# Last layer norm of a decoder layer: the sum of two expert results on TensorE, loads from two queues, part of beta on GpSimd

### Which function is being tuned?

```python
x = _layernorm(x + _attn(x, x, x, ..., True), ln1_g, ln1_b)            # self attention
x = _layernorm(x + _attn(x, encoder_output, encoder_output, ...), ln2_g, ln2_b)
x = _layernorm(x + _moe(x, router_w, router_b, e_w1, e_b1, e_w2, e_b2), ln3_g, ln3_b)

def _layernorm(x, g, b):
    m = x.mean(-1, keepdims=True)
    v = ((x - m) ** 2).mean(-1, keepdims=True)
    return (x - m) / jnp.sqrt(v + 1e-05) * g + b
# x: (16, 128, 128) float32; _moe sends each token to 2 of 8 experts and adds the two weighted outputs
```

### What was edited?

TensorE adds the two choices of a quarter: two products with the identity, accumulated in one PSUM bank for each quarter. Mean, variance and normalisation read the bank. SyncE loads the first choice of all quarters and ScalarE's queue the second. Ahead of the sums, TensorE runs 28 products of two constant bf16 tiles with 512 columns each, into a bank that nobody reads. Beta of the first two quarters is added by GpSimd, and VectorE's order is written out anew, with the four measures ahead of nearly everything else. The load of `b1_rows` counts on the semaphore of four other early loads, whose waits go from 64 to 80.

```diff
+        WARM = 28
+        BY_POOL = 2
...
+        def load_results(eng, c):
+            for n in range(SLOTS - AHEAD, SLOTS):
+                scattered(eng, n)
+            src = results[c * T_ALL:(c + 1) * T_ALL, :].rearrange("(p b) d -> p b d", p=P)
+            for q in range(TAIL):
+                eng.dma_start(yy[c][:, TN * q:TN * q + TN, :], src[:, TN * q:TN * q + TN, :]).then_inc(s_yy[q], 16)
+        def sum_bank(q):
+            return bank[q][:, :].rearrange("p (b d) -> p b d", b=TN)
...
@@ block.sync
-            for n in range(SLOTS - AHEAD, SLOTS):
-                scattered(sp, n)
+            load_results(sp, 0)
             for q in range(TAIL):
-                for c in range(TOPK):
-                    src = results[c * T_ALL:(c + 1) * T_ALL, :].rearrange("(p b) d -> p b d", p=P)
-                    sp.dma_start(yy[c][:, TN * q:TN * q + TN, :], src[:, TN * q:TN * q + TN, :]).then_inc(s_yy[q], 16)
-            for q in range(TAIL):
-                sp.wait_ge(s_o3, TN * (q + 1))
+                if q < BY_POOL:
+                    sp.wait_ge(s_o3_pool, q + 1)
+                else:
+                    sp.wait_ge(s_o3, q - BY_POOL + 1)
                 sp.dma_start(out[TN * q:TN * q + TN].rearrange("b p d -> p b d"), o3[:, TN * q:TN * q + TN, :]).then_inc(s_out, 16)
...
@@ block.tensor
+            take(ACT_BANK)
+            for _ in range(WARM):
+                pe.matmul(bank[ACT_BANK][:, :], ones_bf[:, :], causal_bf[:, :].rearrange("q (o n) -> q o n", o=1).to_broadcast([P, J, P]), start=True, stop=True)
+            for q in range(TAIL):
+                take(q)
+                pe.wait_ge(s_yy[q], 32)
+                t = slice(TN * q, TN * q + TN)
+                for c in range(TOPK):
+                    ins = pe.matmul(sum_bank(q), ident, yy[c][:, t, :], start=(c == 0), stop=(c == TOPK - 1))
+                ins.then_inc(s_y3, 1)
...
@@ block.scalar
+            load_results(act, 1)
             for q in range(TAIL):
...
-                    act.activation(y3[:, b, :], y3[:, b, :], ACT.Identity, bias=off3[:, b:b + 1], scale=rs3[:, b:b + 1]).then_inc(s_xn3, 1)
+                    act.activation(y3[:, b, :], sum_bank(q)[:, b - TN * q, :], ACT.Identity, bias=off3[:, b:b + 1], scale=rs3[:, b:b + 1]).then_inc(s_xn3, 1)
...
@@ block.vector
-            def add_and_measure(q):
-                t = slice(TN * q, TN * q + TN)
-                dve.wait_ge(s_yy[q], 32)
-                dve.tensor_tensor(y3[:, t, :], yy[0][:, t, :], yy[1][:, t, :], ALU.add).then_inc(s_y3, 1)
+            def measure(q):
                 dve.wait_ge(s_y3, q + 1)
                 for b in range(TN * q, TN * q + TN):
-                    dve.bn_stats(bs3[:, b, 0:6], y3[:, b, :]).then_inc(s_bs3, 1)
+                    dve.bn_stats(bs3[:, b, 0:6], sum_bank(q)[:, b - TN * q, :]).then_inc(s_bs3, 1)
...
-            for q in range(TAIL + 2):
-                if q < TAIL:
-                    add_and_measure(q)
-                if 1 <= q <= TAIL:
-                    offset(q - 1)
-                if q >= 2:
-                    times_gamma(q - 2)
-                    plus_beta(q - 2)
+            measure(0)
+            measure(1)
+            offset(0)
+            measure(2)
+            offset(1)
+            measure(3)
+            times_gamma(0)
+            offset(2)
+            times_gamma(1)
+            offset(3)
+            times_gamma(2)
+            plus_beta(2)
+            times_gamma(3)
+            plus_beta(3)
@@ block.gpsimd, behind deviation(0) to deviation(3)
+            def plus_beta(q):
+                t = slice(TN * q, TN * q + TN)
+                pool.wait_ge(s_g3, q + 1)
+                pool.tensor_tensor(o3[:, t, :], y3[:, t, :], beta3[:, :].rearrange("q (o d) -> q o d", o=1).to_broadcast([P, TN, D]), ALU.add).then_inc(s_o3_pool, 1)
+            for q in range(BY_POOL):
+                plus_beta(q)
```

More of the change, by code:

```diff
@@ L263, in build @@
             sb(f"tb_square{n}", [1, a, b]) for n, (a, b) in enumerate(((EXPERTS, T_ALL // P), (E9, EXPERTS), (LATE, EXPERTS), (LATE, E9), (LATE, E9))))
-        s_table, s_weights, s_counts, s_b1, s_b1_rows = sem("table"), sem("expert_weights"), sem("counts"), sem("b1"), sem("b1_rows")
+        s_table, s_weights, s_counts, s_b1 = sem("table"), sem("expert_weights"), sem("counts"), sem("b1")
         slot_expert_i, slot_row_i = sb("slot_expert", [1, SLOTS], I32), sb("slot_row", [1, SLOTS], I32)
@@ L288, in build @@
         s_yy = [sem(f"yy{q}") for q in range(TAIL)]
-        s_off3, s_y3, s_bs3, s_ba3, s_rs3, s_xn3, s_g3, s_o3 = (sem("t_" + n) for n in "off3 y3 bs3 ba3 rs3 xn3 g3 o3".split())
+        s_off3, s_y3, s_bs3, s_ba3, s_rs3, s_xn3, s_g3, s_o3, s_o3_pool = (sem("t_" + n) for n in "off3 y3 bs3 ba3 rs3 xn3 g3 o3 o3_pool".split())
         s_out, s_spread0, s_pool_ones = sem("s_out"), sem("s_spread0"), sem("pool_ones")
@@ L639, in load_late @@
                 sp.dma_start(rows_sb[:, :, :], rows_of_results).then_inc(s_late, 16)
-                sp.dma_start(b1_rows[:, :], moe["b1"].rearrange("e (c f) -> (e c) f", c=FC)).then_inc(s_b1_rows, 16)
+                sp.dma_start(b1_rows[:, :], moe["b1"].rearrange("e (c f) -> (e c) f", c=FC)).then_inc(s_late, 16)
                 sp.wait_ge(s_pool_ones, 2)
@@ L855, in route @@
                 if not after_pair(p):
-                    pe.wait_ge(s_late, 64)
+                    pe.wait_ge(s_late, 80)
                 pe.wait_ge(CA.s_x1, p * 2 + 2)
@@ L890, in bias_columns @@
             def bias_columns(k, n, u):
-                pe.wait_ge(s_b1_rows, 16)
+                pe.wait_ge(s_late, 80)
                 take(ACT_BANK)
@@ L1197, in gate @@
                 if not after_pair(p):
-                    dve.wait_ge(s_late, 64)
+                    dve.wait_ge(s_late, 80)
                 half = slice(2 * (p % 2), 2 * (p % 2) + 2)
@@ L1372, in plus_beta @@
                 dve.wait_ge(s_g3, q + 1)
-                dve.tensor_tensor(o3[:, t, :], y3[:, t, :], beta3[:, :].rearrange("q (o d) -> q o d", o=1).to_broadcast([P, TN, D]), ALU.add).then_inc(s_o3, TN)
-            for q in range(TAIL + 2):
-                if q < TAIL:
-                    add_and_measure(q)
-                if 1 <= q <= TAIL:
-                    offset(q - 1)
-                if q >= 2:
-                    times_gamma(q - 2)
-                    plus_beta(q - 2)
+                dve.tensor_tensor(o3[:, t, :], y3[:, t, :], beta3[:, :].rearrange("q (o d) -> q o d", o=1).to_broadcast([P, TN, D]), ALU.add).then_inc(s_o3, 1)
+            measure(0)
[12 more added lines that the diff above has]
+            plus_beta(3)
         @block.gpsimd
```

### What did one profiled run look like?

The page is one execution under the profiler, slowest core; times in us unless marked ns, Lnnn a source line. Parts: engine busy times, 40 slices in busy tenths (PEclk is TensorE's granted clock), DMA queues, the critical chain, the costliest instruction groups (busy, mean ns, idle before and its releaser), DMA issues. The chain is left out here.

```text
span 394.1 us, 8753 instructions
## 1 busy us (share of the span) xinstructions
PE 315.6 (80%) x2244; PEld 237.2 (60%) x2244; DVE 252.0 (64%) x822; ACT 225.5 (57%) x562; POOL 183.3 (47%) x260
## 2 busy tenths in 40 slices
PE   2679899999999797998789868689867569999400
PEld 1537576776777565764555534487757569999400
DVE  7161847668678855689568687267657745666266
ACT  4227487676967554966555634468755525555223
POOL 9404343254651475534563637304356375555431
PEclk9878999999999788999999968899998988999855
DMA  6552333246372434261456638141270033211063
GB/s 206 133 166 62 75 75 89 71 101 169 73 191 59 95 105 142 67 156 59 111 149 194 196 110 250 39 93 30 71 238 27 17 90 88 73 44 32 12 207 106
DMA packets 35046, 42.09 MB, mean 107 GB/s; under 512 B 5818, under 2 KB 26159, under 8 KB 35000
## 3 DMA queue, kind: packets, MB, share of 16 engines
q1 hardware_dynamic: 32728, 37.31, 35.3%
q0 software_dynamic: 2272, 4.24, 3.4%
HBM read 13.66 MB, written 14.79 MB: 72 GB/s over the span
## 5 line engine op out<-in xcount | busy, mean ns | idle before, releaser
L1404 POOL TENSOR_SCALAR_AFFINE_SELECT sa_pt<-sa_pt 128x512 f32<-128x512 f32 x64 | 38.6, 639 | 56.0 <-ACT sa_pt L1008 55.5
L1064 ACT ACTIVATE sa_us<-bank,expert_b 128x128 f32<-128x128 f32 x156 | 44.9, 372 | 30.6 <-PE bank L911 28.8
L1441 POOL DMA_INDIRECT results<-sa_us,sa_pt x39 | 40.7, 1043 | 31.8 <-DVE sa_us L1339 26.7
L924 PE MATMUL bank<-sa_over_qm,sa_us 128*128 x312 | 43.8, 285 | 8.0 <-DVE yb L1337 3.5
L1137 DVE TENSOR_REDUCE sa_nm<-bank 128x4 f32<-128x512 f32 x64 | 41.1, 682 | 9.1 <-PE bank L797 8.8
L911 PE MATMUL bank<-xsT,sa_pt 128*128 128x128 f32 x312 | 45.2, 294 | 1.1 <-DVE sa_pt L1327 1.0
L924 PEld LDWEIGHTS bank<-sa_over_qm,sa_us 128*128 128x128 f32 x312 | 39.0, 196 | 11.1 <-issue 11.1
L1436 POOL DMA_INDIRECT dispatched<-r_sent,r_row x32 | 31.4, 981 | 29.9 <-issue 19.3
L911 PEld LDWEIGHTS bank<-xsT,sa_pt 128*128 128x128 f32 x312 | 41.4, 208 | 3.2 <-DVE xsT L1326 1.2
L1008 ACT ACTIVATE ca_pt<-bank 77x512 f32<-77x512 f32 x64 | 34.6, 588 | 11.3 <-PE bank L817 11.1
L1008 ACT ACTIVATE sa_pt<-bank 128x512 f32<-128x512 f32 x64 | 34.5, 597 | 5.1 <-PE bank L817 3.7
(11 more groups left out here) (214 smaller groups left out, 753.1 us busy)
## 6 DMA issues: line engine op xcount, KB each, us to landing
dispatched<-filler SPq DMA_DIRECT2D x17, 520.0 KB, 5.2
sa_km<-sa_ku SPq DMA_DIRECT2D x32, 128.0 KB, 2.4
sa_qm<-sa_qu SPq DMA_DIRECT2D x32, 96.0 KB
ca_qm<-ca_qu SPq DMA_DIRECT2D x32, 96.0 KB
sa_pt<-dispatched SPq DMA_DIRECT2D x39, 65.0 KB, 1.8
ca_km<-ca_ku SPq DMA_DIRECT2D x32, 77.0 KB, 2.1
sa_over_km<-in_e_w SPq DMA_DIRECT2D x1, 2048.0 KB, 11.1
sa_pt<-results SPq DMA_DIRECT2D x8, 256.0 KB, 4.4
```

Of the source, the lines that this page charges most:

```text
L924: ins = pe.matmul(bank[b][:, 0:D], hid[n % 2][:, c, :], w2[:, bass.ds(expert, 1), c, :].rearrange("f o d -> f (o d)"), start=(c == 0), sto ...
L1064: act.activation(hid[n % 2][:, c, :], bank[b][:, P * (c if n < EARLY else c % 2):][:, 0:P], ACT.Gelu, bias=b1[:, bass.ds(expert * FC + c, ...
L1404: pool.affine_select(out=blockg, in_=blockg, compare_op=ALU.is_ge, fill=0.0, base=0, pattern=[[0, J], [1, P]], channel_multiplier=-1).then ...
L1441: pool.indirect_dma_start(out=results, out_offset=bass.IndirectOffsetOnAxis(ap=xs[n % RING][:, P:P + 1].bitcast(I32), axis=0), in_=ys[n % ...
```

### How long did it take before?

| what | value |
|---|---|
| time, median of 3 runs | 393.96 us |
| the profiled execution: its own time, and its span | 396.04 us, 394.1 us |
| busy share of the span: PE, DVE, ACT, POOL | 80%, 64%, 57%, 47% |
| DMA engines and bytes moved, mean over the span | 107 GB/s |
| granted TensorE clock, 366 to 373 us and 373 to 377 us of the span | 0.93, 0.50 |
| VectorE busy, 377 to 391 us of the span | 12.45 us of 14 |
| bytes moved by DMA from 373 to 377 us and from 377 to 382 us | 198 and 261 GB/s |

### What happened to the run time?

New time over old: 1.0076, so slower.

The kernel became slower: 396.48 us (median of 7 runs, 394.45 to 399.45) against 393.93 us (7 runs), a ratio of 1.0076 with a 95% interval from 1.0039 to 1.0114, or about 3.0 us. Every ratio is against runs of the kernel before made beside it (7 here; 29, of median 394.33 us, or 19, of 394.83 us, in the experiments) and leaves out executions more than 1.5% above the fastest of their kernel. The profiled execution of after took 394.45 us with a span of 392.7 us, and it was the quickest of its kernel; that of before, 396.04 us and 394.1 us, was slower than all seven runs of its kernel. The two spans therefore say the opposite of the times, and they differ mostly ahead of the change: the first load of the tail was issued at 367.62 us of the span after and at 373.05 before.

A forecast was written before the change was run, and what follows sets the result against it. The prediction took loads, then VectorE, to bound the tail; 0.3 us gained by the last root and about 0.8 us from quarters landing earlier gave 1.1 us in all, so 392.9 us, range 391.0 to 396.2.

The forecast's parts named there:

- VectorE bound the tail and would lose 4.1 us of work: In the tail, VectorE binds after the loads, busy 12.45 of 14 us; four sums and two betas of 0.69 us leave it.
- TensorE's sums stand in series: In the tail, TensorE's sums take 1.78 us a quarter and replace shorter ones in series, so only 0.3 us is gained.
- the quarters would land 0.8 us earlier by two queues: At the tail's loads, two queues halve the 3.65 us of issue; the quarters land about 0.8 us earlier.
- nearly the same chain would follow the last root: Behind the last quarter's root on GpSimd, at 387.6 us for 387.9 before: offset, ScalarE, gamma, beta, store, nearly as before.
- the clock holds: On TensorE ahead of the sums, constant products of about 6 us keep full clock until the loads; sums end at 384.8 us.
- the strongest way to slower: In TensorE's sums, if the clock falls, a quarter takes 3.56 us, sums end at 391.3, the kernel takes about 399.8 us.
- beta on GpSimd (1.9 us a quarter) would only crowd the last stores: In the tail, GpSimd's beta takes 1.9 us a quarter; its two stores crowd the last two, which limits more gain.

### Why was the prediction wrong?

The measured outcome has two causes, of nearly the same size in the traces, and both were shown. **TensorE's sums ran partly at half clock**: in the traced execution their eight products (16 records) took 8.81 us where 7.10 us were needed, 1.7 us. With 37 constant products for 28 and nothing else altered, the clock stayed whole in the trace and the kernel took 0.9997 (0.9968 to 1.0026) of the time before, where the change took 1.0076 (1.0039 to 1.0114). **Beta on GpSimd cost about 2 us**: with 37 products and the clock whole, the tail (from the issue of the first load of the results to the end) was 23.4 us with beta of two quarters on GpSimd and 21.5 us without; put into the old kernel with nothing else but the moved load of `b1_rows`, it made that 1.0052 (1.0017 to 1.0088) times as long. The times of the two kernels with 37 products, 0.9997 with it and 0.9979 without, are too close to show it.

The prediction was 392.9 us, 1.1 us faster, in a range of 391.0 to 396.2 us; 396.48 us was measured, by the ratio 3.0 us slower. The two costs, 1.7 and 1.9 us, which its sum put at nothing, are most of these 4.1 us.

*That VectorE bound the tail and would lose 4.1 us of work, but that TensorE's sums stand in series.* This held. A quarter's sum at full clock was put at 1.78 us from the expert products' rate and took 1.77 us (four quarters in 7.10 us), against 0.69 us on VectorE.

*That the quarters would land 0.8 us earlier by two queues, and the end come 0.8 us earlier with them.* The landing was right for the last quarter: 8.7 us behind the first issue, and 8.4 to 8.9 over the four traces with two queues, for 9.5 before and 9.5 to 10.3 over the three with one. But the first quarter came later, 4.4 us for 4.0 (4.4 to 4.5 for 3.9 to 4.0 over these traces), perhaps because both queues had the next quarters under way beside it; no run tested that. The sums start with the first quarter and then run almost without a pause, so the first landing sets their end and the last one doesn't. At full clock they end 11.6 us behind the first issue (4.5 and 7.1), where the prediction's terms give 11.8 for the old loads and 11.0 for the new: little of the 0.8 us was left.

*That nearly the same chain would follow the last root.* In the change itself GpSimd's delays came into that chain, as told below. With both costs taken out (beta on VectorE, 37 products) the kernel stood at 0.9979 (0.9941 to 1.0017), no clear gain. Its last root ended 14.5 us behind the first issue, 0.4 us earlier than before. But the new order leaves VectorE with the first two quarters' gammas and betas at that moment, so the last offset began 1.2 us behind the root, for 0.1 before, and the last beta ended at 18.8 us, for 18.35. So this kernel pays for beta on VectorE in place of the delays on GpSimd, and is not the change at its best.

*That the clock holds, with the sum worked out at full clock, and its fall named only as the strongest way to slower, priced at a clock of 0.50 throughout (399.8 us).* This step failed. The 28 products ended 2.3 us ahead of the first sum; the clock was still 1.00 when the sums began and fell to 0.50 1.4 us later, for some 3.4 us. The price was thus 1.7 us, and not the 6.5 us by which half clock throughout would have put back the end of the sums. In the traced execution with beta back on VectorE, again with 28 products and 2.3 us of idleness, it did not fall, so this cost comes and goes; with 37 products and 0.3 to 0.4 us of idleness, the two traces show 1.00 through all sums. Two of the prediction's additions are slightly off, with no bearing on the outcome: 384.8, 1.3 and 1.42 make 387.5 and not 387.6, and by the same terms the time at half clock is about 400.1 us.

*That beta on GpSimd (1.9 us a quarter) would only crowd the last stores.* This step failed as well, though the price was fair (1.26 and 1.78 us). The stores were not the point: the last one landed 2.4 us behind the last beta, for 2.3 before. The two engines' contention and the end of GpSimd's program were. VectorE's last offset, of 0.16 us before, took 1.15 us, and the third quarter's beta, of 0.69 us, took 1.63 us. Each began while GpSimd was inside one of its betas and ended behind it, the offset at once and the beta after 0.54 us. The offset lies on the path, as ScalarE waits for it; of the second, part was hidden behind ScalarE. Together they put the last beta 1.4 us further back: measured from the first issue, the last root was 1.14 us later than before and the last beta 2.50 us. On such contention the Trainium skill says in "SBUF — State Buffer", section "Who interferes with whom": a VectorE instruction with two inputs in SBUF contends with a GpSimd instruction that reads SBUF, and the one issued first goes first. The trace agrees in both orders. GpSimd was first in the two cases of 1.15 and 1.63 us. The third quarter's gamma on VectorE began just ahead of GpSimd's second beta and kept its 0.68 us, and it was that beta which took 1.78 us, for the first one's 1.26.

*The end of GpSimd was not in the sum at all.* GpSimd's closing DRAIN ended 5.87 to 5.89 us behind its last operation in all seven traces of this study, and the program ends only behind it. Before, this was hidden by chance: the last root ended at 387.92, the closing at 393.81, and the last store was in at 393.7. The two betas put GpSimd's last operation 3.0 us behind its last root, and 1.45 us of that stood bare at the end of the program. In the old kernel a memset of 0.10 us behind the last gamma left the closing 2.9 us behind the last store.

What stays open: how often the clock falls with 28 products, since each kernel was traced once; why the kernel with 37 products and beta on GpSimd was no slower than before (0.9997) when its traced tail was 2.3 us longer, of which up to 1 us can be the quick tail of the trace before; and whether the moved load of `b1_rows` matters by itself, since it was never moved alone and the time ahead of the tail varies by more than 6 us from trace to trace.

### What carries over to other kernels?

Work on an idle engine is not free if that engine's end is waited for: look up how long each engine takes to close behind its last instruction, and add it to the path before giving it a late operation. An operation moved to GpSimd can hold up VectorE instructions with two SBUF operands that run beside it, as here an offset of 0.16 us that took 1.15 us; keep it away from those on the path. Constant products that are to hold TensorE's clock up should last until the work arrives: with 2.3 us between, the clock fell in one of two traced executions, and with 0.3 to 0.4 us in neither of two. When the time ahead of the change varies more than the change is worth, measure traces from the first event that the change touches, and take more than one.

### What did the runs show of the hardware?

GpSimd's DRAIN at the program's end lasts 5.87 to 5.89 us from its last operation, be that a reciprocal root, an addition over 512 columns or a memset of 0.10 us. What it is made of was not tried. TensorE's clock can fall while TensorE is busy: in one execution it fell 1.4 us after work had resumed from 2.3 us of idleness, and came back about 3.4 us later; in another, after the same idleness, it did not fall. Beside an addition on GpSimd, two VectorE instructions of 0.16 and 0.69 us took 1.15 and 1.63 us; a VectorE instruction that had begun first kept its time, and GpSimd's addition took 1.78 us for 1.26.
